# Attention scores by one 32-bit product per tile, and the join of the expert rows moved to VectorE

## The chip, the core and the metric

The kernel runs on one core of a Trainium2 chip. The metric is the time of one execution on the device in microseconds (us). The engines are TensorE (PE, with PEld for its weight loads), VectorE (DVE), ScalarE (ACT), GpSimd (POOL) and SyncE (SP, which here issues most DMAs).

## The reference

The input x is 2 x 512 tokens of 512 numbers. It is normalised (xn); then an attention with a window of 64 tokens and a mixture of experts are added to it.

```python
xn = _layernorm(x)
q = xn @ wq.T                      # 32 heads of 128
k, v = xn @ wk.T, xn @ wv.T        # 8 heads of 128, each shared by 4 query heads
s = q . k / sqrt(128), masked to 0 <= i - j < 64
o = softmax(s) @ v ;  attn = o @ wo.T
logits = xn @ W_gate + b_gate      # 8 experts, the best 2 of each token
y_e = relu(xn @ W_e + b_e) ;  ffn = mean of the 2 chosen
out = x + attn + ffn
```

## The kernel before

**Split operands.** Nearly every product is made with operands split in two: a value x is kept as hi (a copy of x in the type fp32r) and lo = x - hi. `product` (L1097) multiplies hi by hi, hi by lo and lo by hi, so that one product of 128 rows costs three weight loads and three passes of the columns. ScalarE makes the hi part (a copy), VectorE or GpSimd the lo part (a subtraction). GpSimd does it for all weights in the loop (`lo`, L478).

**Passes and steps.** After a prologue (normalisation, routing, all of v, q and k of the first head group) there are 8 passes, one for each key head g with its 4 query heads. A pass has 10 steps (`a_pass` on TensorE, L1270; the same step numbers on the other engines). Step s below 8 makes the scores of unit s (128 tokens, 4 tiles of 128 x 96); step s from 1 to 8 transposes the probabilities of unit s - 1 (L1300) and multiplies them with v (`heads`, L1251); step s from 2 on adds unit s - 2 to the output (`output_hi`, `output_lo`, L1231 and L1244). Into the steps are laid 10 "items" (`ITEMS`, L34), each a projection of 128 x 512 that makes k or one of the four q heads of half the tokens, and the products of up to three expert tiles (`Y_STEP`, L42: tile 0 at step 2, tile 1 at step 4, tile 2 at step 7; the last pass has only two tiles). The order of work on each engine is written out by hand; engines meet at semaphores.

**Scores.** For each tile TensorE issues q_hi against the keys' hi and lo side by side (192 columns, L1287) and q_lo against the keys' hi (96 columns, L1289). VectorE adds the mask to the small sums (L1032, L1034 or L1038), then adds the main sums (L1041), takes the maximum (L1046); ScalarE makes the exponentials (L743); VectorE divides by their sum (L1070, L1072). TensorE transposes the result, ScalarE and VectorE split it into pT_hi (L733) and pT_lo (L1053), and `heads` waits for pT_lo.

**Items.** TensorE writes an item into one of two PSUM banks. ScalarE copies the hi part (L625, L627) and VectorE subtracts it for the lo part (`item`, L805, operations at L811 and L814); the bank is free, and the q or k ready, when VectorE is done (`item_out`). At steps 0, 1 and 8 VectorE takes an item before the scores of the step.

**Expert rows.** GpSimd gathers 128 rows of xn (`gather`, L543), each split in two planes of 16 bits; SP turns them with a transposing DMA (L318); ScalarE joins the planes (`rows_joined`, L712: L716 writes every second 16-bit element, L718 the others, both into the tile `planes[1]`, and signals `x_joined`); then it copies the whole into PSUM (p_y, L723) and into xgT_hi (L724), and VectorE makes xgT_lo from p_y (L1003). `JOIN_STEP` (L40) puts the joins at steps 2 and 5 and, for the next pass, step 8; `X_STEP` (L41) puts L723 and L724 at steps 9, 3 and 5.

**Who waits for `x_joined`.** SP waits for it before it loads e1b, and before the load of q0 and the next transposing DMA (L401, L409). GpSimd waits for it in `gather` (L547): the gather of tile 0 of the next pass needs the join of tile 2 of this pass. In GpSimd's order (L563) this gather stands between the scatter of tile 1 (`add(g, 1)`) and the two lo parts of the weights of tile 2, e2a and e2b (L482), which the expert product of step 7 needs.

```python
                if not last:
                    gather(g + 1, 0)
                    for name in ("e2a", "e2b"):
                        lo(name, split_count(g, name, last))
                    add(g, 2)
```

Of the kernel before, what the change touches and what calls it, by code (L numbers as in the profile page):

```python
# [11 lines left out]
HG = 4  # L12
# [28 lines left out]
X_STEP = {1: 0, 3: 1, 5: 2}  # L41
# [58 lines left out]
def build(nc, x, wq, wkv, wo, wg, bg, we, be, out):  # L100
# [14 lines left out]
    with ctx:  # L115
# [16 lines left out]
        kT_both = sb("kT", [P, 2, NB, KCOLS], f32r)  # L132
        kT = kT_both[:, 0, :, :], kT_both[:, 1, :, :]
# [3 lines left out]
        qT = pair("qT", [P, NB, NQ, HG, QB])  # L137
        w_v = w_e, w_o
        v_new = [h[:, 1, :, :, :].rearrange("p j h q -> p (j h q)").rearrange("p (s n) -> p s n", s=VS) for h in qT]
# [69 lines left out]
        p_main, p_small = p_scores[:, :, 0, 0:KW], p_scores[:, :, 1, 0:KW]  # L209
# [26 lines left out]
        item_mm, item_hi, item_out = sem("item_mm"), sem("item_hi"), sem("item_out")  # L236
        s_mm, s_masked, s_read, s_max = sem("s_mm"), sem("s_masked"), sem("s_read"), sem("s_max")
# [208 lines left out]
        def _(pool):  # L446
# [148 lines left out]
        def _(act):  # L595
            for signal in (p_exp, pt_hi, o_hi, x_joined, x_hi, y_relu):
                act.sem_inc(signal, FREE)
# [21 lines left out]
            def item(g, half, i):  # L619
                kind, n = ITEM[i]  # L620
                b = half % 2
                act.wait_ge(item_mm, nth(g, half, i) + 1)
                src = p_item[(half * NI + i) % 2]
                if kind == "k":
                    nc.scalar.copy(kT[0][:, b, W:KCOLS], src[:, :]).then_inc(item_hi, 1)  # L625
                else:
                    nc.scalar.copy(qT[0][:, b, :, n, :],  # L627
                                   src[:, :].rearrange("p (j q) -> p j q", j=NQ)).then_inc(item_hi, 1)
# [83 lines left out]
            def rows_joined(g, c, last):  # L712

                act.wait_ge(xt_in, g * (16 * MP) + 16 * (c + 1))
                joined = planes[1][:, :].rearrange("p (a c h) -> p a c h", a=KC, h=2)
                nc.scalar.copy(joined[:, :, :, 0], xgT_planes[:, 0:KC, :]).then_inc(x_low, 1)  # L716
                act.wait_ge(x_low, g * MP + c + 1)
                nc.scalar.copy(joined[:, :, :, 1], xgT_planes[:, KC:2 * KC, :]).then_inc(x_joined, 1)  # L718

            def rows_hi(g, c):  # L720

                act.wait_ge(x_joined, tile(g, c) + 1)
                nc.scalar.copy(p_y[:, :], whole)  # L723
                nc.scalar.copy(xgT[0][:, :, :].rearrange("p k c -> p (k c)"), whole).then_inc(x_hi, 1)  # L724

            def a_step(g, s, last):
# [30 lines left out]
                if tile_at(JOIN_STEP, s, last) is not None:  # L757
                    rows_joined(g, JOIN_STEP[s], last)
# [20 lines left out]
                if s == T and not last:  # L779
                    rows_joined(g + 1, 0, False)  # L780
# [4 lines left out]
            rows_joined(0, 0, False)  # L785
# [9 lines left out]
        def _(dve):  # L795
            for signal in (s_masked, s_read, s_max, p_inv, p_norm, pt_lo, o_lo, out_acc, x_lo, y_bias):
                dve.sem_inc(signal, FREE)
# [6 lines left out]

            def item(g, half, i):  # L805
                kind, n = ITEM[i]
                b = half % 2
                src = p_item[(half * NI + i) % 2]
                dve.wait_ge(item_hi, nth(g, half, i) + 1)
                if kind == "k":  # L810
                    nc.vector.tensor_tensor(kT[1][:, b, W:KCOLS], src[:, :], F(kT[0])[:, b, W:KCOLS],  # L811
                                            ALU.subtract).then_inc(item_out, 1)
                else:
                    nc.vector.tensor_tensor(qT[1][:, b, :, n, :], src[:, :].rearrange("p (j q) -> p j q", j=NQ),  # L814
                                            F(qT[0])[:, b, :, n, :], ALU.subtract).then_inc(item_out, 1)
# [167 lines left out]
            item(0, 0, 0)  # L983
# [5 lines left out]
            for i in range(1, NI):  # L989
                item(0, 0, i)  # L990
# [28 lines left out]
            def a_pass(g, last):  # L1019
                for s in range(STEPS):  # L1020
                    mine = items_in(s, last)
                    ahead = int(s in ITEM_AHEAD)
                    for half, i in mine[:ahead]:
                        item(g, half, i)
                    if s < T:

                        dve.wait_ge(s_mm, unit(g, s + 1))
                        dve.wait_ge(pt_mm, unit(g, max(s - 1, 0)))
                        scores = pr[:, s % 2, :, :]
                        if s % TB == 0:  # L1030

                            nc.vector.scalar_tensor_tensor(scores[:, 0:2, :], p_small[:, 0:2, :], SCALE, mask[:, 0:2, :],  # L1032
                                                           ALU.mult, ALU.add)
                            nc.vector.scalar_tensor_tensor(scores[:, 2:4, :], p_small[:, 2:4, :], SCALE,  # L1034
                                                           mask[:, 2:3, :].to_broadcast([P, 2, KW]),
                                                           ALU.mult, ALU.add).then_inc(s_masked, 1)
                        else:
                            nc.vector.scalar_tensor_tensor(scores, p_small, SCALE, mask[:, 2:3, :].to_broadcast([P, 4, KW]),  # L1038
                                                           ALU.mult, ALU.add).then_inc(s_masked, 1)
# [3 lines left out]
                        if light(s - 1, last):  # L1043
                            heads_lo(g, s - 1)
                        dve.wait_ge(s_read, unit(g, s + 1))
                        nc.vector.tensor_reduce(nmax[:, s % 2, :], scores, AX.X, ALU.max, negate=True).then_inc(s_max, 1)  # L1046
                    if s >= T and light(s - 1, last):
                        if s > T:
                            dve.wait_ge(out_mm, unit(g, T - 1))
                        heads_lo(g, s - 1)  # L1050
                    if 1 <= s <= T:
                        dve.wait_ge(pt_hi, unit(g, s))
                        nc.vector.tensor_tensor(pT[1][:, :, :, :].rearrange("p j h q -> p (j h q)"), p_pt[:, :],  # L1053
# [299 lines left out]
```

## Time and profile before

| | |
|---|---|
| median of 3 runs | 666.65 us (666.08 to 666.73) |
| profiled execution | 667.78 us; span of its instructions 666.0 us |
| busy: weight loads, DVE, ACT, POOL | 84%, 59%, 58%, 45% of the span |
| chain of work that ended last | PE 84%, DVE 6%, ACT 5%, issue 3%, DMA 1% |
| mean granted TensorE clock | 0.995 |

Busy time of TensorE is laid over by pipelining: a matmul of 512 columns is shown as some 0.39 us, but the next starts sooner. What a matmul costs is therefore read from one start to the next. A time in square brackets at the end of a row is the time the engine was idle before it, with what ended the wait.

### The profile page before, as it was taken

The numbers are of one execution on the slowest core, as the hardware profiler recorded it, in microseconds if no ns is written. First come the engines' busy times: TensorE is split into PE (matmuls) and PEld (weight loads), VectorE is DVE, ScalarE is ACT, GpSimd is POOL, SyncE is SP. The second block draws the span as 40 slices with busy tenths as digits, with TensorE's granted clock in tenths as the row PEclk, the third lists the DMA queues.
The fourth block names the chain that finished last, engine by engine and source line by source line (L and its number), as shares of the span: only waits on it lengthen the run. The fifth ranks groups of instructions, "written<-read, shape, count | busy, mean of one in ns | idle before, by whom it ended". The sixth has DMA issues, their size and how long they took to land.

```text
span 666.0 us, 11320 instructions
## 1 busy us (share of the span) xinstructions
PE 655.6 (98%) x3516; PEld 560.4 (84%) x3516; DVE 395.1 (59%) x772; ACT 387.6 (58%) x974; POOL 301.4 (45%) x281
## 2 busy tenths in 40 slices
PE   8999989999999999999999999999999999999997
PEld 8888878888888888888888888888888888888886
DVE  6746355653776467653766467644776367644685
ACT  4562277734785357834784358735883468635743
POOL 3172164620774256720763255721763265622625
PEclk9999989999999999999999999999999999999999
DMA  8766955516483358526492458516691558516525
GB/s 294 284 254 260 268 151 150 157 30 199 132 230 68 88 177 214 146 33 213 136 218 51 101 197 211 128 31 201 156 211 39 126 185 205 122 31 202 112 67 203
DMA packets 89154, 104.60 MB, mean 157 GB/s; under 512 B 30128, under 2 KB 60848, under 8 KB 89136
## 3 DMA queue, kind: packets, MB, share of 16 engines
q1 hardware_dynamic: 83360, 89.96, 45.1%
q0 software_dynamic: 5776, 14.42, 11.2%
q8 instruction: 9, 0.15, 0.1%
q14 instruction: 9, 0.07, 0.0%
HBM read 77.09 MB, written 21.23 MB: 148 GB/s over the span
## 4 chain that ended last, share of the span: by engine, by line
PE 84%; DVE 6%; ACT 5%; issue 3%; DMA 1%; SPq 0%; ACTq 0%; DVEq 0%
PE p_item L1103 23%; PE p_out L1241 17%; PE p_y L1103 10%; PE p_out L1247 9%; PE p_o L1103 7%; PE p_item L1148 5%; PE p_scores L1287 5%; PE p_pt L1300 4%; PE p_scores L1289 2%; ACT w_e_hi L617 2%; DMA stage<-in_wkv 1%; DVE ring L1041 1%; ACT ring L743 1%; ACT qT_hi L627 1%; DVE nmax L1046 1%
## 5 line engine op out<-in xcount | busy, mean ns | idle before, releaser
L482 POOL TENSOR_TENSOR w_e_lo<-stage,w_e_hi 128x1024 fp32r<-128x1024 f32 x46 | 114.3, 2603 | 134.0 <-ACT w_e_hi L617 133.9
L743 ACT ACTIVATE ring<-ring,nmax 128x96 f32<-128x96 f32 x256 | 92.9, 365 | 52.5 <-DVE nmax L1046 52.2
L1103 PE MATMUL p_item<-xT_hi,w_q_hi 128*128 128x512 f32 x256 | 103.6, 405 | 0.0
L1103 PE MATMUL p_item<-xT_hi,w_q_lo 128*128 128x512 f32 x256 | 100.0, 391 | 0.0
L1103 PE MATMUL p_item<-xT_lo,w_q_hi 128*128 128x512 f32 x256 | 100.0, 390 | 0.0
L1241 PE MATMUL p_out<-w_o_hi,oT_hi 128*128 128x512 f32 x252 | 99.2, 394 | 0.0
L1241 PE MATMUL p_out<-w_o_lo,oT_hi 128*128 128x512 f32 x252 | 98.2, 390 | 0.0
L814 DVE TENSOR_TENSOR qT_lo<-p_item,qT_hi 128x512 fp32r<-128x512 f32 x64 | 44.2, 691 | 72.1 <-ACT qT_hi L627 72.1
L488 POOL TENSOR_TENSOR carry<-iota_e 128x1 f32<-128x1 f32 x69 | 17.6, 255 | 139.0 <-ACT y L766 116.6
L997 DVE TENSOR_TENSOR acc<-p_out,acc 128x512 f32<-128x512 f32 x63 | 43.2, 686 | 49.0 <-PE p_out L1247 49.0
L1247 PE MATMUL p_out<-w_o_hi,oT_lo 128*128 128x512 f32 x252 | 67.5, 389 | 0.0
L769 ACT CAST oT_hi<-p_o 128x512 fp32r<-128x512 f32 x64 | 37.3, 584 | 45.5 <-PE p_o L1103 45.5
L733 ACT CAST pT_hi<-p_pt 128x512 fp32r<-128x512 f32 x64 | 37.7, 590 | 43.9 <-PE p_pt L1300 43.9
L1103 PE MATMUL p_o<-pT_hi,v 128*128 128x256 f32 x256 | 57.5, 287 | 3.9 <-DVE pT_lo L1053 3.5
L1014 DVE TENSOR_TENSOR oT_lo<-p_o,oT_hi 128x512 fp32r<-128x512 f32 x64 | 44.1, 689 | 27.0 <-ACT oT_hi L769 24.8
L1287 PE MATMUL p_scores<-kT,qT_hi 128*128 128x192 f32 x256 | 59.9, 305 | 0.0
L1289 PE MATMUL p_scores<-kT,qT_lo 128*128 128x96 f32 x256 | 58.1, 233 | 0.0
L1103 PEld LDWEIGHTS p_item<-xT_hi,w_q_lo 128*128 128x128 f32 x256 | 48.1, 188 | 10.8
L1247 PEld LDWEIGHTS p_out<-w_o_hi,oT_lo 128*128 128x128 f32 x252 | 47.2, 188 | 9.9
L1241 PEld LDWEIGHTS p_out<-w_o_lo,oT_hi 128*128 128x128 f32 x252 | 47.3, 188 | 9.6
L1103 PEld LDWEIGHTS p_item<-xT_lo,w_q_hi 128*128 128x128 f32 x256 | 48.3, 189 | 8.4
L1241 PEld LDWEIGHTS p_out<-w_o_hi,oT_hi 128*128 128x128 f32 x252 | 47.3, 188 | 9.5
(185 smaller groups left out, 1524.1 us busy)
## 6 DMA issues: line engine op xcount, KB each, us to landing
stage<-in_we SPq DMA_DIRECT2D x46, 512.0 KB, 4.6
stage<-in_wq SPq DMA_DIRECT2D x16, 512.0 KB, 5.4
v<-v_rows SPq DMA_DIRECT2D x32, 256.0 KB, 3.2
stage<-in_wo SPq DMA_DIRECT2D x16, 512.0 KB, 7.1
be_b<-in_be SPq DMA_DIRECT2D x23, 256.0 KB, 3.8
v_rows<-qT_hi SPq DMA_DIRECT2D x16, 256.0 KB, 2.1
v_rows<-qT_lo SPq DMA_DIRECT2D x16, 256.0 KB, 2.8
v<-v_rows SPq DMA_DIRECT2D x32, 128.0 KB, 3.1
```

The source lines that it names most:

```text
L482: nc.gpsimd.tensor_tensor(lo_ap, staged(name), F(hi_ap), ALU.subtract).then_inc(w_split, 1)
L733: nc.scalar.copy(pT[0][:, :, :, :].rearrange("p j h q -> p (j h q)"), p_pt[:, :]).then_inc(pt_hi, 1)
L743: e = nc.scalar.activation(pr[:, s % 2, c, :], pr[:, s % 2, c, :], ACT.Exp, bias=nmax[:, s % 2, c:c + 1], scale=1.0, accum_out=rsum[:, s % ...
L769: nc.scalar.copy(oT[0][:, :, :].rearrange("p h (c q) -> p c h q", c=4), p_o[:, :].rearrange("p (c h q) -> p c h q", c=4, h=HG)).then_inc(o ...
L814: nc.vector.tensor_tensor(qT[1][:, b, :, n, :], src[:, :].rearrange("p (j q) -> p j q", j=NQ), F(qT[0])[:, b, :, n, :], ALU.subtract).then ...
L997: nc.vector.tensor_tensor(acc[:, u, :], src[:, :], acc[:, u, :], ALU.add).then_inc(out_acc, 1)
L1014: nc.vector.tensor_tensor(oT[1][:, :, :].rearrange("p h (c q) -> p c h q", c=4), p_o[:, :].rearrange("p (c h q) -> p c h q", c=4, h=HG), F ...
L1103: ins = nc.tensor.matmul(out_ap, a, b, start=(n == 1), stop=(n == 3 * len(terms)))
L1241: nc.tensor.matmul(output_bank(u, last)[:, :], oT[0][:, h, :], w_o[n][:, h, :], start=(h + n == 0), stop=False)
L1247: ins = nc.tensor.matmul(output_bank(u, last)[:, :], oT[1][:, h, :], w_o[0][:, h, :], start=False, stop=(h == HG - 1))
L1287: nc.tensor.matmul(p_scores[:, c, :, 0:KW], q_hi, kT_both[:, :, b, keys], start=True, stop=False, skip_group_check=True)
L1289: ins = nc.tensor.matmul(p_scores[:, c, 1, 0:KW], q_lo, kT[0][:, b, keys], start=False, stop=True, skip_group_check=True)
```

## The change

The scores come from one product of unsplit 32-bit q and k per tile. q and k are kept once, in fp32; ScalarE's copy of an item is all that is left of it, and signals `item_out`. VectorE's `item`, the second score operation (L1041) and the semaphores s_masked and item_hi go. The low part of v in the prologue gets a tile of its own (v_low), as it lay in the low half of q. The two copies of the join move from ScalarE to the end of VectorE's steps 2, 5 and 8 (behind `heads_lo`), with a wait for xgT_hi of the tile before. The copy into p_y (L723) goes; VectorE reads `planes[1]` instead. xgT_hi and xgT_lo of tile 2 move from step 5 to step 6. TensorE's expert product waits for `y_relu`. VectorE's passes are written as ScalarE's are (step 0 of the next pass at the end of the loop's body), in the same order of steps.

```diff
-X_STEP = {1: 0, 3: 1, 5: 2}
+X_STEP = {1: 0, 3: 1, 6: 2}
...
-        kT_both = sb("kT", [P, 2, NB, KCOLS], f32r)
-        kT = kT_both[:, 0, :, :], kT_both[:, 1, :, :]
+        kT = sb("kT", [P, NB, KCOLS])
...
-        qT = pair("qT", [P, NB, NQ, HG, QB])
+        qT = sb("qT", [P, NB, NQ, HG, QB])
+        v_low = sb("v_low", [P, VS, DM], f32r)
...
-                nc.gpsimd.memset(F(kT[0])[:, b, 0:W], 0.0)
-                nc.gpsimd.memset(F(kT[1])[:, b, 0:W], 0.0)
+                nc.gpsimd.memset(kT[:, b, 0:W], 0.0)
...
-                    nc.scalar.copy(kT[0][:, b, W:KCOLS], src[:, :]).then_inc(item_hi, 1)
+                    nc.scalar.copy(kT[:, b, W:KCOLS], src[:, :]).then_inc(item_out, 1)
...
-            def rows_joined(g, c, last):
-
-                act.wait_ge(xt_in, g * (16 * MP) + 16 * (c + 1))
-                joined = planes[1][:, :].rearrange("p (a c h) -> p a c h", a=KC, h=2)
-                nc.scalar.copy(joined[:, :, :, 0], xgT_planes[:, 0:KC, :]).then_inc(x_low, 1)
-                act.wait_ge(x_low, g * MP + c + 1)
-                nc.scalar.copy(joined[:, :, :, 1], xgT_planes[:, KC:2 * KC, :]).then_inc(x_joined, 1)
-
             def rows_hi(g, c):
 
                 act.wait_ge(x_joined, tile(g, c) + 1)
-                nc.scalar.copy(p_y[:, :], whole)
+                act.wait_ge(y_mm, tile(g, c))
                 nc.scalar.copy(xgT[0][:, :, :].rearrange("p k c -> p (k c)"), whole).then_inc(x_hi, 1)
...
+            def rows_joined(g, c):
+
+                dve.wait_ge(xt_in, g * (16 * MP) + 16 * (c + 1))
+                dve.wait_ge(x_hi, tile(g, c))
+                joined = planes[1][:, :].rearrange("p (a c h) -> p a c h", a=KC, h=2)
+                nc.vector.tensor_copy(joined[:, :, :, 0], xgT_planes[:, 0:KC, :]).then_inc(x_low, 1)
+                dve.wait_ge(x_low, g * MP + c + 1)
+                nc.vector.tensor_copy(joined[:, :, :, 1], xgT_planes[:, KC:2 * KC, :]).then_inc(x_joined, 1)
...
-                    nc.vector.tensor_tensor(xgT[1][:, :, :].rearrange("p k c -> p (k c)"), p_y[:, :],
+                    nc.vector.tensor_tensor(xgT[1][:, :, :].rearrange("p k c -> p (k c)"), planes[1][:, :].bitcast(fp32),
...
-                            nc.vector.scalar_tensor_tensor(scores, p_small, SCALE, mask[:, 2:3, :].to_broadcast([P, 4, KW]),
-                                                           ALU.mult, ALU.add).then_inc(s_masked, 1)
-                        dve.wait_ge(s_masked, unit(g, s + 1))
-                        nc.vector.scalar_tensor_tensor(scores, p_main, SCALE, scores, ALU.mult, ALU.add
-                                                       ).then_inc(s_read, 1)
+                        nc.vector.scalar_tensor_tensor(scores, p_tiles, SCALE, mask[:, 2:3, :].to_broadcast([P, 4, KW]),
+                                                       ALU.mult, ALU.add).then_inc(s_read, 1)
...
+                if 1 <= s <= T and not light(s, last):
+                    heads_lo(g, s)
+                if tile_at(JOIN_STEP, s, last) is not None:
+                    rows_joined(g, JOIN_STEP[s])
+                if s == T and not last:
+                    rows_joined(g + 1, 0)
...
                     pe.wait_ge(x_lo, tile(g, c) + 1)
+                    pe.wait_ge(y_relu, tile(g, c))
...
-                            q_hi, q_lo = cut(qT, A, b, 4 * t + c, A, A)
                             keys = slice(j * W + i * QB, j * W + i * QB + KW)
-                            nc.tensor.matmul(p_scores[:, c, :, 0:KW], q_hi, kT_both[:, :, b, keys],
-                                             start=True, stop=False, skip_group_check=True)
-                            ins = nc.tensor.matmul(p_scores[:, c, 1, 0:KW], q_lo, kT[0][:, b, keys],
-                                                   start=False, stop=True, skip_group_check=True)
+                            ins = nc.tensor.matmul(p_scores[:, c, 0, 0:KW], qT[:, b, 4 * t + c, :, :], kT[:, b, keys],
+                                                   start=True, stop=True, skip_group_check=True)
```

## Rows read from the trace of the kernel before

**Rows 1.** The page: busy time of each engine, its share, its instructions.

```profile
PE 655.6 (98%) x3516; PEld 560.4 (84%) x3516; DVE 395.1 (59%) x772; ACT 387.6 (58%) x974; POOL 301.4 (45%) x281
```

**Rows 2.** Timeline, TensorE, scores of one unit: start us, us, instruction, idle before.

```profile
309.47 0.39 PE L1103 MATMUL p_item<-xT_hi,w_k_lo 128*128 128x512 f32 x1
309.69 0.25 PE L1287 MATMUL p_scores<-kT,qT_hi 128*128 128x192 f32 x1
...
310.52 0.46 PE L1103 MATMUL p_item<-xT_hi,w_q_hi 128*128 128x512 f32 x1
310.82 0.40 PE L1103 MATMUL p_item<-xT_lo,w_q_hi 128*128 128x512 f32 x1
```

**Rows 3.** Timeline, TensorE, prologue: the 8 unsplit 32-bit products of the routing.

```profile
45.49 1.90 PE L1197 MATMUL p_y<-fold,stage 128*128 128x8 f32 x16
47.24 0.47 PE L1148 MATMUL p_item<-w_e_hi,xT_hi 128*128 128x512 f32 x1
47.55 0.39 PE L1148 MATMUL p_item<-w_e_lo,xT_hi 128*128 128x512 f32 x1
```

**Rows 4.** Groups by line and shape, TensorE, 32-bit transposes: busy us, mean ns.

```profile
L1300 PE MATMUL p_pt<-ident,ring 128*128 128x128 f32 x256 | 40.3, 280 | 0.8 <-DVE ring L1072 0.8
```

**Rows 5.** Timeline, TensorE, steps 1 to 3 of the third pass.

```profile
243.09 0.47 PE L1103 MATMUL p_item<-xT_hi,w_q_hi 128*128 128x512 f32 x1
...
246.26 0.38 PE L1103 MATMUL p_o<-pT_hi,v 128*128 128x256 f32 x1 [0.16 <-DVE pT_lo L1053]
...
247.07 0.25 PE L1287 MATMUL p_scores<-kT,qT_hi 128*128 128x192 f32 x1
...
251.08 0.48 PE L1241 MATMUL p_out<-w_o_hi,oT_hi 128*128 128x512 f32 x1
...
255.87 0.48 PE L1103 MATMUL p_item<-xT_hi,w_q_hi 128*128 128x512 f32 x1
...
258.71 0.39 PE L1241 MATMUL p_out<-w_o_hi,oT_hi 128*128 128x512 f32 x1
```

**Rows 6.** Timeline, VectorE, step 1 of the same pass.

```profile
244.39 0.56 DVE L1041 SCALAR_TENSOR_TENSOR ring<-p_scores,ring 128x384 f32<-128x384 f32 x1
244.98 0.55 DVE L1046 TENSOR_REDUCE nmax<-ring 128x4 f32<-128x384 f32 x1
```

**Rows 7.** Timeline, TensorE, steps 1 and 2 of the first pass.

```profile
94.86 0.57 PE L1103 MATMUL p_o<-pT_hi,v 128*128 128x256 f32 x1 [2.91 <-DVE pT_lo L1053]
...
102.73 0.48 PE L1241 MATMUL p_out<-w_o_hi,oT_hi 128*128 128x512 f32 x1
```

**Rows 8.** Windows, first pass: length, busy us of each engine, PEclk, DMA share, GB/s.

```profile
95.00:98.00 3.00, 3.00 (x15) 3.00 (x15) 2.34 (x5) 1.77 (x6) 3.00 (x3) 0.50 1.02 282
```

**Rows 9.** Timeline, TensorE, steps 5 to 7 of the second pass.

```profile
202.24 0.28 PE L1103 MATMUL p_o<-pT_hi,v 128*128 128x256 f32 x1
...
202.95 0.25 PE L1287 MATMUL p_scores<-kT,qT_hi 128*128 128x192 f32 x1
...
210.44 0.25 PE L1287 MATMUL p_scores<-kT,qT_hi 128*128 128x192 f32 x1
...
211.66 0.48 PE L1103 MATMUL p_y<-w_e_hi,xgT_hi 128*128 128x512 f32 x1
```

**Rows 10.** Timeline, ScalarE, step 5 of the second pass.

```profile
201.37 0.77 ACT L718 COPY planes<-planes 128x512 uint16<-128x512 uint16 x1
```

**Rows 11.** Timeline, GpSimd, from that join on.

```profile
202.23 0.19 POOL L488 TENSOR_TENSOR carry<-iota_e 128x1 f32<-128x1 f32 x1 [1.81 <-ACT planes L718]
...
204.17 4.76 POOL L482 TENSOR_TENSOR w_e_lo<-stage,w_e_hi 128x1024 fp32r<-128x1024 f32 x2
```

**Rows 12.** Timeline, VectorE: the first operation behind `heads_lo` of step 6, second pass.

```profile
211.87 0.55 DVE L1038 SCALAR_TENSOR_TENSOR ring<-p_scores,mask 128x384 f32<-128x384 f32 x1
```

**Rows 13.** Groups by line and shape, VectorE: one input, both sides in SBUF.

```profile
L867 DVE TENSOR_SCALAR ring<-acc,mv,rs 128x512 f32<-128x512 f32 x8 | 4.0, 542 | 0.1
```

**Rows 14.** Groups by line and shape, ScalarE: the second copy of the join.

```profile
L718 ACT COPY planes<-planes 128x512 uint16<-128x512 uint16 x23 | 17.9, 777 | 0.7
```

More of the change, by code:

```diff
@@ L131, in build @@
         stage = sb("stage", [P, 4, 1024])
-        kT_both = sb("kT", [P, 2, NB, KCOLS], f32r)
-        kT = kT_both[:, 0, :, :], kT_both[:, 1, :, :]
+        kT = sb("kT", [P, NB, KCOLS])
         v_both = sb("v", [P, NB, 2, TB, 2, HD], f32r)
         v = v_both[:, :, 0, :, :, :], v_both[:, :, 1, :, :, :]
-        qT = pair("qT", [P, NB, NQ, HG, QB])
+        qT = sb("qT", [P, NB, NQ, HG, QB])
+        v_low = sb("v_low", [P, VS, DM], f32r)
         w_v = w_e, w_o
-        v_new = [h[:, 1, :, :, :].rearrange("p j h q -> p (j h q)").rearrange("p (s n) -> p s n", s=VS) for h in qT]
+        v_new = [qT[:, 1, :, :, :].rearrange("p j h q -> p (j h q)").rearrange("p (s n) -> p s n", s=VS).bitcast(f32r), v_low]
         ring_all = sb("ring", [P, 2 * 4 * KS + 2 * DM])
@@ L208, in build @@
         p_scores = ctx.enter_context(nc.psum_tensor("p_scores", [P, 4, 2, P], fp32))
-        p_main, p_small = p_scores[:, :, 0, 0:KW], p_scores[:, :, 1, 0:KW]
+        p_tiles = p_scores[:, :, 0, 0:KW]
         p_logit = [p_scores[:, 2 * h:2 * h + 2, :, :].rearrange("p a b n -> p (a b n)") for h in range(2)]
@@ L235, in build @@
         v_in = [sem("v_in0"), sem("v_in1")]
-        item_mm, item_hi, item_out = sem("item_mm"), sem("item_hi"), sem("item_out")
-        s_mm, s_masked, s_read, s_max = sem("s_mm"), sem("s_masked"), sem("s_read"), sem("s_max")
+        item_mm, item_out = sem("item_mm"), sem("item_out")
+        s_mm, s_read, s_max = sem("s_mm"), sem("s_read"), sem("s_max")
         p_exp, p_inv, p_norm = sem("p_exp"), sem("p_inv"), sem("p_norm")
@@ L595, in _ @@
         def _(act):
-            for signal in (p_exp, pt_hi, o_hi, x_joined, x_hi, y_relu):
+            for signal in (p_exp, pt_hi, o_hi, x_hi, y_relu):
                 act.sem_inc(signal, FREE)
@@ L624, in item @@
                 if kind == "k":
-                    nc.scalar.copy(kT[0][:, b, W:KCOLS], src[:, :]).then_inc(item_hi, 1)
+                    nc.scalar.copy(kT[:, b, W:KCOLS], src[:, :]).then_inc(item_out, 1)
                 else:
-                    nc.scalar.copy(qT[0][:, b, :, n, :],
-                                   src[:, :].rearrange("p (j q) -> p j q", j=NQ)).then_inc(item_hi, 1)
+                    nc.scalar.copy(qT[:, b, :, n, :],
+                                   src[:, :].rearrange("p (j q) -> p j q", j=NQ)).then_inc(item_out, 1)
             def v_hi_half(n):
@@ L778, in a_step @@
                     hi("k", arrived(g, "k"))
-                if s == T and not last:
-                    rows_joined(g + 1, 0, False)
                 if s > T and not last:
@@ L795, in _ @@
         def _(dve):
-            for signal in (s_masked, s_read, s_max, p_inv, p_norm, pt_lo, o_lo, out_acc, x_lo, y_bias):
+            for signal in (s_read, s_max, p_inv, p_norm, pt_lo, o_lo, out_acc, x_joined, x_lo, y_bias):
                 dve.sem_inc(signal, FREE)
@@ L803, in link @@
                 dve.wait_ge(dve_chain, chain[0])
[L805 to L815, printed above, removed]
             def v_lo_half(n):
@@ L982, in _ @@
                 v_lo_half(n)
-            item(0, 0, 0)
             dve.wait_ge(table_mm, 1)
@@ L988, in _ @@
             nc.vector.memset(pr_zero, 0.0)
-            for i in range(1, NI):
-                item(0, 0, i)
             def add_out(g, u, last):
@@ L1092, in _ @@
+            a_step(0, 0, False)
+            rows_joined(0, 0)
+            with dve.Fori(0, G - 1) as g:
+                for s in range(1, STEPS):
+                    a_step(g, s, False)
+                a_step(g + 1, 0, False)
+            for s in range(1, STEPS):
+                a_step(G - 1, s, True)
         @block.tensor
```

110 lines of the change are left out of this document (47 added, 63 removed).

## The prediction

> **What bounds the kernel now.** I read the page first: TensorE is busy for 98% of the span [rows 1], so VectorE and ScalarE, which the change relieves, can give time back only where TensorE waits for them. Busy time says little of a matmul's price, so I then read the timeline of TensorE from start to start: a product of 512 columns begins 0.22 us before the next one [rows 2], the items, outputs and expert products follow each other at that pace, and they wait for no buffer. Laid beside this pace, the eight passes have two kinds of holes that VectorE ends. In the first pass TensorE idles 2.91 us for pT_lo, and the clock it is then granted is 0.50, that is 1.2 GHz in place of 2.4, until shortly before the outputs of step 2 [rows 7, 8]. In each of the seven later passes the same wait at step 1 is short: the 12 products ahead of `heads` take 3.17 us where 12 others behind a transpose take 2.84, and `heads` itself 0.81 instead of 0.71 [rows 5, 9]. Everything else is TensorE at its pace.
>
> **The scores on TensorE.** Per tile go two weight loads and two runs of columns; in comes one product, which the 32-bit products of the routing show as two instructions (16 for 8 products) [rows 3]. Their price has no row at 96 columns, so I bound it. Now: 8 instructions take from 309.69 to 310.82 less one pace of 0.227, 0.90 us or 0.113 each. The routing's, with 8 columns: 45.49 to 47.55 less 0.227, 1.83 us for 16 or 0.115 each. With so few columns this is the weight load, and the scores of before stand at the same 0.113 with 96 to 192 columns: the load sets both. From above: a 32-bit transpose runs 128 columns per instruction in a modelled 280 ns, between 250 for 192 columns and 390 for 512 [rows 2, 4], so one instruction seems to pass its columns about twice; 192 column times are 0.085 us at 0.227 for 512, under the load. I take 0: the count of instructions stays 512 for the whole kernel, at one load each. The ends: 2 ns less each, -1 us, and the second rival below.
>
> **What VectorE and ScalarE lose.** VectorE loses the second score operation, 0.56 us a unit with 0.03 to the next dependent operation [rows 6], and the lo part of every item; ScalarE loses both copies of the join, 0.78 each [rows 14], and the copy into p_y. Nearly all of this lies beside TensorE's work and is worth nothing. It counts at the two holes.
> - Later passes: pT_lo comes behind the scores and the maximum of step 1, so it comes 0.59 us sooner for the removed operation and more for the item ahead of it. The loss there is 3.17 - 2.84 plus 0.81 - 0.71, 0.43 us, which is less than 0.59: it goes. 7 x 0.43 = 3.0 us.
> - First pass: ScalarE comes late to pT_hi because exponentials, weight casts, the join and the copy into p_y stand in one row in front. It loses 2 x 0.78 and the p_y copy, some 2.1 us, and its exponentials begin about 1 us sooner (VectorE's kT_lo and second score operation are gone). That is over the 2.91 us of idle time, and VectorE's join at the end of step 0 runs beside ScalarE's casts. Without the idle stretch there is nothing ahead of a fall of the clock, which was at full before it. From the first `heads` to the first output it takes 7.87 us, in a later pass 4.82 [rows 5, 7]: 3.05; the idle time beyond a later pass's 0.16 is 2.75; with the 0.43 that a later pass loses too, 6.2 us.
>
> Sum of the gains: 9.2 us. Next in line there are GpSimd's lo parts of the output weights, whose chain starts at ScalarE's cast behind the exponentials of step 0 and so comes about 1 us sooner as well.
>
> **What moves: the join.** It leaves the middle of ScalarE's steps 2, 5 and 8 for the end of VectorE's, behind `heads_lo`. Behind it on VectorE wait the scores of the next step, which have over 2 us before TensorE wants them. Who waits for `x_joined`:
> - Step 2: SP, with the load of q0 and the next transposing DMA behind it on the queue. Some 2 us later; the cast of q0 comes at step 4, more than 5 us behind the landing. 0.
> - Step 8: the join is through before ScalarE's item of step 9. 0.
> - Step 5: GpSimd's gather for the next pass, and behind it in GpSimd's order e2a and e2b, which the expert product of step 7 needs. Let E be the start of the scores of step 6, 202.95 [rows 9]. Today the join ends at 202.14, E - 0.81 [rows 10]; GpSimd starts at 202.23 and has e2b ready at 208.93 [rows 11], 6.79 us behind the join; TensorE starts the product at 211.66, E + 8.71 [rows 9], so 2.7 us are spare. After the change the join can start where the operation behind `heads_lo` starts today: 211.87 for the step boundary at 210.44, E + 1.43 [rows 9, 12]. Two copies of length d with 0.03 between them end at E + 1.46 + 2d. The spare time is gone.
>
> No row shows such a copy on VectorE. Nearest is the operation with one input, both sides in SBUF, 512 elements: 0.54 us [rows 13]; I take it, as the copy has the same shape. Ends: half of it, 0.27, and ScalarE's 0.78 for the same copy [rows 14]. With 0.54 the join ends at E + 2.54, e2b at E + 9.33, and with 0.13 for the hand-over (an estimate, near the 0.16 of [rows 5]) the product starts at E + 9.46: a new wait of 0.75 us at step 7. Seven passes have a tile 2: 5.3 us. With 0.27 it is 0.21 a pass, 1.5 us; with 0.78 it is 1.23, 8.6 us.
>
> The Trainium skill (VectorE: DVE Perf Modes, "The perf-mode tier table") lets a copy within SBUF run at two elements a cycle, and at four only where 16-bit elements lie packed; these are written two apart. With its fixed part of about 150 cycles at 0.96 GHz that is an estimated 0.42 us a copy, a wait of 0.51 us, and a sum 1.7 us lower. The trace has 0.54 for the operation that this rule would put at 0.42.
>
> **Small edits.** xgT_lo reads SBUF in place of PSUM, the same element count: 0. xgT_hi of tile 2 goes from step 5 to 6, and xgT_lo then ends some 1.7 us before step 7's product: 0; the late weights are later. The wait for `y_relu` is for the tile before, done steps earlier: 0. Two memsets in the prologue go beside TensorE's work: 0. ScalarE's copies of the items keep their shape, and the bank comes free sooner, for which nobody waits. v_low only changes an address.
>
> **Sum.** 667.78 of the profiled execution - 9.2 + 5.3 = 663.9; the median of the runs shown is 1.13 below that execution, so **662.7**. With the ends of d: 658.9 and 666.0.
>
> **Rivals.**
> 1. The gain stays whole: the join is no later for GpSimd than its spare time allows (copies of 0.16 us or less, or a VectorE that reaches the end of step 5 sooner). 666.65 - 9.2 = 657.4. Against it: `heads_lo` waits for the products of the same boundary E, which no relief of VectorE moves. 16%.
> 2. Slower: the weight load no longer covers the columns. Where one instruction of the 32-bit product passes its columns four times, 384 column times are 0.170 us against 0.113, 512 times: +29 us. Two groups of scores between E and step 7 then add 0.9 us, which also swallows the new wait: 666.65 - 9.2 + 29 = 686. It decides from about 0.131 us an instruction (9.2 over 512). For it: no row has more than 8 columns in such a product. Against: the transposes [rows 4]. 15%. The Trainium skill (FP8 and Floating Point Precision, "TensorE Precision Notes") names four passes through the array for a true 32-bit product. As four loads, that would be 0.45 us a tile, and 57 us in all; [rows 3] has two loads a product, so it can be only two passes in each.
> 3. The first hole stays: pT_lo is held by something else, say VectorE's join in front of its scores of step 1, long enough for TensorE to idle and the clock to fall. Without the 6.2: 668.9. Against it: by my reckoning pT_lo is over 1 us early. 9%.
> 4. That it doesn't do what it says: q and k would still be split. The diff removes those subtractions. Under 1%.
>
> **Numbers.** Forecast 54%, rivals 16, 15 and 9, the rest for mixtures. A measurement can tell 0.2%, 1.33 us, from no change. Faster (under 665.3): most of the forecast's own range, rival 1 and some mixtures, 69%. The same: the end with slow copies and mixtures, 11%. Slower (over 668.0): rivals 2 and 3 and the rest, 20%. The range from 656.6 to 668.9 takes in rival 1, the ends of d and the edge of rival 3, and leaves rival 2 out.
>
> **What would show it.** Right: 512 score instructions of 96 columns starting 0.11 us apart; no fall of the clock near 95 us; `heads` of step 1 right behind its item; a wait of TensorE before the expert product of step 7 ended by GpSimd's w_e_lo, whose first instruction follows a VectorE copy. Wrong: scores that start further apart, a step 7 without a wait, or a wait of step 3's scores for VectorE's join.

## The result, and the profile after

The changed kernel takes **714.06 us** (median of 4 runs, 713.09 to 715.84); the kernel before, on the same chip, 666.37 (665.16 to 666.73). The ratio is 1.072, with a 95% interval of 1.070 to 1.075: it is slower, by 47.7 us. The profiled execution took 714.54 us, its span 712.8.

I read the page and the mean granted clock first; the page rows are busy time, share of the span and instructions of each engine, and below them the granted clock in 40 slices.

```profile
PE 676.7 (95%) x3516; PEld 576.1 (81%) x3516; DVE 396.7 (56%) x674; ACT 341.5 (48%) x905; POOL 303.6 (43%) x279
...
PEclk9999999999999998999899999999899998999989
```

TensorE has as many instructions as before but is busy for 95% of a longer span [rows 1: 98%], and the granted clock falls again and again. VectorE has 98 instructions fewer than before and is busy no less (395.1 us before): some of its operations have become long.

**What went as forecast.** The timeline of TensorE: the scores of one unit, then steps 1 and 2 of the first pass, then step 1 of a later pass.

```profile
91.32 0.28 PE L1081 MATMUL p_o<-pT_hi,v 128*128 128x256 f32 x1
...
96.11 0.50 PE L1219 MATMUL p_out<-w_o_hi,oT_hi 128*128 128x512 f32 x1
...
322.31 1.02 PE L1265 MATMUL p_scores<-kT,qT 128*128 128x96 f32 x8
...
323.44 0.39 PE L1081 MATMUL p_item<-xT_lo,w_q_hi 128*128 128x512 f32 x1
...
329.91 0.48 PE L1081 MATMUL p_item<-xT_hi,w_q_hi 128*128 128x512 f32 x1
...
332.76 0.28 PE L1081 MATMUL p_o<-pT_hi,v 128*128 128x256 f32 x1
...
333.48 1.03 PE L1265 MATMUL p_scores<-kT,qT 128*128 128x96 f32 x8
```

Four 32-bit products are 8 instructions, and from the first of them to the second product behind them it takes 1.13 us, as in [rows 2]: less one pace of 0.227 that is 0.90 us, 0.113 an instruction, the same as before. In the first pass it takes 4.79 us from `heads` to the output, against 7.87 in [rows 7] and the 4.82 that the prediction took as the goal. In a later pass the 12 products of step 1 take 2.85 and `heads` 0.72, with no wait between them; [rows 5] had 3.17 and 0.81.

**Where the time went.** The waits of TensorE, sorted by what ended them (us in total, times, longest), name the place:

```profile
PE p_o L1081 <- DVE pT_lo L1026: 21.6, 8, 2.7
PE p_y L1081 <- DVE xgT_lo L983: 5.5, 7, 0.8
```

The first row is one wait in each of the eight passes. The timeline of TensorE from step 2 to step 3 of the fourth pass shows it and what follows; the stretch of step 2 at the top is the measure of the normal pace.

```profile
339.43 1.08 PE L1225 MATMUL p_out<-w_o_hi,oT_lo 128*128 128x512 f32 x4
340.35 0.28 PE L1081 MATMUL p_o<-pT_hi,v 128*128 128x256 f32 x1
...
341.06 1.03 PE L1265 MATMUL p_scores<-kT,qT 128*128 128x96 f32 x8
341.93 0.60 PE L1276 MATMUL p_pt<-ident,ring 128*128 128x128 f32 x4
342.29 0.48 PE L1081 MATMUL p_item<-xT_hi,w_q_hi 128*128 128x512 f32 x1
...
345.12 0.39 PE L1219 MATMUL p_out<-w_o_hi,oT_hi 128*128 128x512 f32 x1
...
346.94 1.07 PE L1225 MATMUL p_out<-w_o_hi,oT_lo 128*128 128x512 f32 x4
350.72 0.39 PE L1081 MATMUL p_o<-pT_hi,v 128*128 128x256 f32 x1 [2.72 <-DVE pT_lo L1026]
...
352.25 2.02 PE L1265 MATMUL p_scores<-kT,qT 128*128 128x96 f32 x8 [0.55 <-ACT qT L626]
354.06 1.06 PE L1276 MATMUL p_pt<-ident,ring 128*128 128x128 f32 x4
354.77 0.78 PE L1081 MATMUL p_y<-w_e_hi,xgT_hi 128*128 128x512 f32 x1
...
359.44 0.39 PE L1219 MATMUL p_out<-w_o_hi,oT_hi 128*128 128x512 f32 x1
```

From start to start, the disturbed stretch against the normal one: the low outputs 3.78 us against 0.92, `heads` 1.53 against 0.71, the scores 1.81 against 0.87, the transposes 0.71 against 0.36, twelve products 4.67 against 2.83. That is 6.8 us, and the wait for pT_lo is less than half of it. `heads` still ran at full clock (1.00 from 351.0 to 351.5); its 0.8 us more is for the most part a second wait, 0.55, for ScalarE's q. The rest is TensorE after the waits. The window from 351.9 to 358.7 (length, busy time of each engine, granted clock, DMA share, GB/s) shows why:

```profile
351.90:358.70 6.80, 6.45 (x21) 5.65 (x22) 5.00 (x11) 5.28 (x15) 1.71 (x2) 0.50 0.93 291
```

The granted clock is 0.50 there, the level of 1.2 GHz. Before it fell, at 351.87, TensorE had worked at full clock, stood for 2.72 us, worked for about 1 us and begun to stand again; [rows 8] had shown 0.50 behind a wait of 2.91. Such a stretch comes with the wait in all eight passes, for 6.83 us in five of them and for 3.41 in three, so the pass shown is one of the dearer ones.

What held pT_lo is in the timeline of VectorE at the end of step 2, with that of GpSimd for the same microseconds below it:

```profile
342.43 0.69 DVE L994 TENSOR_TENSOR oT_lo<-p_o,oT_hi 128x512 fp32r<-128x512 f32 x1 [0.55 <-ACT oT_hi L758]
343.04 0.70 DVE L975 COPY planes<-planes 128x512 uint16<-128x512 uint16 x1
343.77 5.27 DVE L977 COPY planes<-planes 128x512 uint16<-128x512 uint16 x1
348.94 0.54 DVE L1014 SCALAR_TENSOR_TENSOR ring<-p_scores,mask 128x384 f32<-128x384 f32 x1
```

```profile
343.44 5.29 POOL L482 TENSOR_TENSOR w_e_lo<-stage,w_e_hi 128x1024 fp32r<-128x1024 f32 x2
...
372.82 0.19 POOL L488 TENSOR_TENSOR carry<-iota_e 128x1 f32<-128x1 f32 x1 [7.89 <-DVE planes L977]
...
374.74 4.76 POOL L482 TENSOR_TENSOR w_e_lo<-stage,w_e_hi 128x1024 fp32r<-128x1024 f32 x2
```

The second copy of the join lasts 5.27 us and ends 0.31 us after GpSimd's two subtractions (348.73). Behind it in VectorE's order stand the scores, the maximum and pT_lo of step 3. All instances of the two copies and of xgT_lo together (ns: least, median, most):

```profile
L975 DVE COPY planes<-planes x23: 449/452/710, 85.5 to 667.3; 128x512 uint16<-128x512 uint16 x23
...
L977 DVE COPY planes<-planes x23: 459/466/5287, 86.0 to 668.0; 128x512 uint16<-128x512 uint16 x23
...
L983 DVE TENSOR_TENSOR xgT_lo<-planes,xgT_hi x23: 679/1073/3699, 90.8 to 677.0; 128x512 fp32r<-128x512 f32 x23
```

Undisturbed, a copy takes 0.45 or 0.46 us and xgT_lo 0.68. The last row leads to the second wait of TensorE, at step 7: xgT_lo of tile 2 (now with both inputs in SBUF) starts at 376.37 on VectorE, lasts 3.69 us beside the last two subtractions of the GpSimd rows above, and TensorE waits 0.79 us for it before the expert product at 380.12. Other operations of VectorE, which read PSUM, keep their time beside GpSimd: oT_lo takes 0.69 us at 335.10, in the middle of GpSimd's subtractions for the output weights (332.00 to 337.20).

**Theory.** A copy of VectorE from SBUF to SBUF, and an operation of VectorE with two inputs in SBUF, are held while GpSimd runs its subtractions on SBUF. The Trainium skill (SBUF — State Buffer, "SBUF: two separate sides") states such a rule: VectorE and GpSimd share a pair of ports, and an operation of VectorE in a mode that uses both ports, or with two inputs in SBUF, locks out GpSimd or is locked out by it for a whole instruction. The trace shows the hold; at step 2 it is longer than one instruction, as 5.27 us is two. In the first pass the same copy is held for one only:

```profile
86.01 2.49 DVE L977 COPY planes<-planes 128x512 uint16<-128x512 uint16 x1
```

```profile
85.74 2.43 POOL L482 TENSOR_TENSOR w_e_lo<-stage,w_e_hi 128x1024 fp32r<-128x1024 f32 x1 [14.10 <-ACT w_e_hi L616]
...
88.14 2.60 POOL L482 TENSOR_TENSOR w_e_lo<-stage,w_e_hi 128x1024 fp32r<-128x1024 f32 x1
```

It ends at 88.50, 0.33 us behind the first subtraction (88.17), while GpSimd's second has begun at 88.14. **Rivals**: the 32-bit scores cost the time; the copies are slow by themselves (16-bit elements stored two apart, or the transfers at that time); any access of VectorE to SBUF is held.

### The profile page after: what moved, and what is told of

It reads as the page before. It is cut to its first block, busy times and chain, and to the rows that moved or that the text cites. A ratio compares the mean times of both kernels' runs of the same rounds, so it can differ in the third digit from the quotient of the medians.

```text
span 712.8 us, 11154 instructions
## 1 busy us (share of the span) xinstructions
PE 676.7 (95%) x3516; PEld 576.1 (81%) x3516; DVE 396.7 (56%) x674; ACT 341.5 (48%) x905; POOL 303.6 (43%) x279
## 4 chain that ended last, share of the span: by engine, by line
PE 72%; DVE 10%; issue 10%; ACT 7%; DVEq 0%; ACTq 0%; POOL 0%; POOLq 0%
PE p_item L1081 25%; PE p_y L1081 10%; PE p_out L1219 10%; PE p_scores L1265 6%; PE p_out L1225 5%; PE p_item L1126 5%; PE p_o L1081 4%; ACT ring L734 4%; DVE xgT_lo L983 4%; PE p_pt L1276 3%; ACT oT_hi L758 1%; DVE planes L975 1%; DVE nmax L1019 1%; DVE ring L1014 1%; ACT qT L626 1%
## 5 line engine op out<-in xcount | busy, mean ns | idle before, releaser
L1265 PE MATMUL p_scores<-kT,qT 128*128 128x96 f32 x512 | 72.9, 289 | 3.0 <-ACT qT L626 3.0
L1265 PEld LDWEIGHTS p_scores<-kT,qT 128*128 128x128 f32 x512 | 69.5, 207 | 6.1 <-issue 4.1
L1081 PEld LDWEIGHTS p_o<-pT_hi,v 128*128 128x128 f32 x256 | 44.9, 194 | 27.2 <-DVE pT_lo L1026 25.0
L626 ACT COPY qT<-p_item 128x512 f32<-128x512 f32 x64 | 36.9, 577 | 43.6 <-PE p_item L1081 43.6
L1026 DVE TENSOR_TENSOR pT_lo<-p_pt,pT_hi 128x512 fp32r<-128x512 f32 x64 | 43.9, 686 | 23.3 <-ACT pT_hi L724 22.8
```

Of the source, the lines that this page charges most:

```text
L626: nc.scalar.copy(qT[:, b, :, n, :], src[:, :].rearrange("p (j q) -> p j q", j=NQ)).then_inc(item_out, 1)
L1081: ins = nc.tensor.matmul(out_ap, a, b, start=(n == 1), stop=(n == 3 * len(terms)))
L1265: ins = nc.tensor.matmul(p_scores[:, c, 0, 0:KW], qT[:, b, 4 * t + c, :, :], kT[:, b, keys], start=True, stop=True, skip_group_check=True)
```

## The experiments

**One half of the change at a time.** Scores alone: the join and the copy into p_y are on ScalarE again, and xgT_lo reads p_y, as before. Join alone: the scores split as before.

```diff
 e1_scores_only, against the changed kernel
-                nc.vector.tensor_copy(joined[:, :, :, 0], xgT_planes[:, 0:KC, :]).then_inc(x_low, 1)
+                nc.scalar.copy(joined[:, :, :, 0], xgT_planes[:, 0:KC, :]).then_inc(x_low, 1)
...
+                nc.scalar.copy(p_y[:, :], whole)
 e2_join_only, against the kernel before
-                nc.scalar.copy(joined[:, :, :, 0], xgT_planes[:, 0:KC, :]).then_inc(x_low, 1)
+                nc.vector.tensor_copy(joined[:, :, :, 0], xgT_planes[:, 0:KC, :]).then_inc(x_low, 1)
...
-                nc.scalar.copy(p_y[:, :], whole)
```

> The 32-bit scores alone; the join, the copy into p_y and xgT_lo out of p_y stay as before, on ScalarE. Theory (VectorE's operations between two SBUF tensors are held while GpSimd runs its subtractions): the scores are free and the two holes that VectorE used to end are gone, so about 657 us (666.4 less 9.2), at least 655 and at most 662; no wait for pT_lo over 1 us at step 3. Rival (the scores cost the time, through the clock or a dearer product): 705 to 714 us, with the wait at step 3 still there.

> The split scores of before, with the join on VectorE, the copy into p_y gone and xgT_lo reading the planes. Theory: eight holes at step 3 of about 6.4 us each and seven at step 7 of about 1 us come on top of before: 666.4 + 51 + 7 = 724 us, 715 at least, since the first pass may lose its hole as ScalarE has less to do; the second copy of the join at step 2 lasts over 4 us in each pass. Rival (the scores cost the time): 660 to 668 us.

Scores alone: 660.23 us, ratio to before 0.990 (0.988 to 0.992). Join alone: 733.07, ratio 1.100 (1.098 to 1.103). The scores are cleared; the join brings the loss. The join alone cost 9 us more than I expected. Its waits suggest where: its VectorE also makes the lo part of q, for which TensorE now waits too.

```profile
PE p_o L1107 <- DVE pT_lo L1048: 28.9, 9, 4.8
PE p_scores L1292 <- DVE qT_lo L801: 7.6, 8, 1.3
PE p_y L1107 <- DVE xgT_lo L999: 5.5, 7, 0.8
```

Nine waits for pT_lo, not eight: the hole of the first pass [rows 7] is still there, at 4.8 us, as the two copies of the first join are held too (1.67 and 2.50 us beside GpSimd's subtractions for tile 0). In the run with the scores alone, where ScalarE still joins, that hole is gone: the scores are enough to close it.

**GpSimd's work taken away, the copies left.** The two subtractions for the second expert tile cover 32 of 1,024 columns.

```diff
                 for name in ("e1a", "e1b"):
-                    lo(name, split_count(g, name, last))
+                    lo(name, split_count(g, name, last), 32)
```

> The changed kernel, with GpSimd's two subtractions for the weights of the second expert tile cut from 1,024 columns to 32 each; the low parts of the other columns are left out. Every transfer and every copy of the join stays. Theory: the second copy of the join at step 2 falls from 5.27 to about 0.46 us, the wait at step 3 goes in all eight passes, 714 - 51 = 663 us (659 to 667). Rival (the transfers on the queues, or the 16-bit stores two apart, slow the copy): the copy stays near 5 us and the time at 710 to 714.

667.10 us, ratio 1.001 (1.000 to 1.002), which is 0.1 us above the range that I gave. The second copy (here L979) has a median of 0.465 us, and TensorE has no wait for pT_lo left; its most, 2.486, is one instance in the first pass, for which TensorE does not wait. The transfers and the 16-bit stores are the same and innocent. What remains is the other wait:

```profile
L979 DVE COPY planes<-planes x23: 459/465/2486, 87.4 to 627.8; 128x512 uint16<-128x512 uint16 x23
...
PE p_y L1083 <- DVE xgT_lo L985: 5.5, 7, 0.8
```

**The copies moved, nothing taken away.** All three joins ahead of `heads_lo` (oT_lo).

```diff
+                if tile_at(JOIN_STEP, s, last) is not None:
+                    rows_joined(g, JOIN_STEP[s])
+                if s == T and not last:
+                    rows_joined(g + 1, 0)
                 if 1 <= s <= T and not light(s, last):
                     heads_lo(g, s)
-                if tile_at(JOIN_STEP, s, last) is not None:
-                    rows_joined(g, JOIN_STEP[s])
-                if s == T and not last:
-                    rows_joined(g + 1, 0)
```

> The changed kernel, with the join of VectorE ahead of oT_lo in steps 2, 5 and 8 in place of behind it; nothing else. GpSimd's subtractions of step 2 begin at 343.4 in the profiled pass and the join can then start near 341.9. Theory: both copies are through before GpSimd begins, 0.46 us each, the wait at step 3 goes, and the join of step 5 comes 0.6 us sooner for GpSimd as well: 658 to 665 us. Rival (something in the copies themselves or the transfers at that time): a copy of some 5 us stays, 710 us or more.

**659.09 us**, ratio 0.989 (0.987 to 0.991): the same instructions as the changed kernel, 55 us faster. VectorE at step 2 of the fourth pass, with GpSimd's row of the same place below it:

```profile
323.04 0.45 DVE L975 COPY planes<-planes 128x512 uint16<-128x512 uint16 x1
323.53 0.47 DVE L977 COPY planes<-planes 128x512 uint16<-128x512 uint16 x1
```

```profile
324.90 5.33 POOL L482 TENSOR_TENSOR w_e_lo<-stage,w_e_hi 128x1024 fp32r<-128x1024 f32 x2
```

Both copies are through 0.9 us before GpSimd starts. Of TensorE's waits for VectorE one is left within the passes, 0.8 us at the end of the last.

**The two waits apart.** First the join ahead in step 2 alone; then, in addition, ScalarE's copy into p_y is back and xgT_lo reads PSUM.

```diff
 e5_ahead_step2, against the changed kernel
+                if s == 2:
+                    rows_joined(g, 1)
                 if 1 <= s <= T and not light(s, last):
                     heads_lo(g, s)
-                if tile_at(JOIN_STEP, s, last) is not None:
+                if s > 2 and tile_at(JOIN_STEP, s, last) is not None:
 e6_step2_py, in addition
-                    nc.vector.tensor_tensor(xgT[1][:, :, :].rearrange("p k c -> p (k c)"), planes[1][:, :].bitcast(fp32),
+                    nc.vector.tensor_tensor(xgT[1][:, :, :].rearrange("p k c -> p (k c)"), p_y[:, :],
```

> The changed kernel with the join ahead of oT_lo in step 2 alone; in steps 5 and 8 it stays behind it. Theory: the hole at step 3 goes as with all three joins moved (659.1), and the wait at step 7 stays, 7 x about 1.07 us by the run with short subtractions: 666.6 us (665 to 668), with xgT_lo at step 6 near 3.7 us. Rival (the join's place in steps 5 and 8 does not matter): 659 us.

> As the run with the join ahead in step 2 alone, and in addition ScalarE again copies the rows into p_y and xgT_lo reads them there, in PSUM. Theory A (the wait at step 7 is xgT_lo, held because both its inputs lie in SBUF): xgT_lo falls to 0.69 us, the wait is then ended by w_e_lo, which in the changed kernel was complete about 0.3 us after TensorE was ready, and the time is 659.1 + 7 x 0.3 to 0.6 = 661 to 663 us. Theory B (the step that the prediction priced: GpSimd's weights are late by 0.59 us or more, and where xgT_lo reads does not matter): 664 to 667 us.

666.41 us (ratio 1.000, 0.999 to 1.002) and 663.26 (0.995, 0.994 to 0.997). The wait at step 7 in the one, then in the other:

```profile
PE p_y L1083 <- DVE xgT_lo L983: 5.5, 7, 0.8
```

```profile
PE p_y L1083 <- POOL w_e_lo L482: 2.2, 7, 0.3
```

With xgT_lo out of PSUM (0.69 us in all 23 instances) the wait is ended by GpSimd's w_e_lo, as the prediction had it. Theory A named the releaser and the length of the wait; the time is 0.3 us above its range. From run to run the medians give the price of each step: from 659.09, with all joins ahead, 4.17 more (7 x 0.60) with the joins of steps 5 and 8 behind `heads_lo` and xgT_lo out of PSUM; 3.15 more (7 x 0.45) with xgT_lo held; and 47.65 more (8 x 5.96) with the join of step 2 behind `heads_lo`, which is the changed kernel's 714.06. The first price is the least certain: from the last run below, 660.04, it is 3.22 (7 x 0.46).

**How long is the hold?** GpSimd's two subtractions in eight pieces, back to back; and, in another kernel, whole but with a wait of GpSimd for its own end behind each.

```diff
 e8_pieces
-                nc.gpsimd.tensor_tensor(lo_ap, staged(name), F(hi_ap), ALU.subtract).then_inc(w_split, 1)
+                for i in range(4):
+                    at = slice(i * 256, (i + 1) * 256)
+                    ins = nc.gpsimd.tensor_tensor(lo_ap[:, at], staged(name)[:, at], F(hi_ap)[:, at], ALU.subtract)
+                ins.then_inc(w_split, 1)
 e10_link (one piece)
+                pool.wait_ge(w_split, count)
```

> The changed kernel with each of GpSimd's two subtractions of step 2 cut into four of 256 columns, back to back without a wait between them; same columns in all. Theory A (VectorE gets its turn at the next boundary between two of GpSimd's instructions): the second copy lasts at most some 1.2 us, the hole at step 3 goes, and the time is about 667 us. Theory B (VectorE gets no turn as long as GpSimd's next instruction is ready, so that the copy is held through all of them): the copy lasts 5.3 us or a little more, and the time is 714 to 725 us.

> The changed kernel with one wait more: in step 2 GpSimd waits for the end of its first subtraction (and of its second) before it issues what follows, so that its next instruction is not ready the moment the first one ends. Theory A (VectorE gets its turn where GpSimd has nothing ready): the second copy lasts until the first subtraction ends, 2.4 to 2.9 us in place of 5.27; the wait of 2.70 us for pT_lo at step 3 shrinks by about 2.6 us, too little is left for the clock to fall, and the time is that of the run with the join ahead in step 2 alone, 666.4 us (666 to 669). Theory B (VectorE is held until GpSimd has nothing left to do at all): the copy stays at 5 us or more and the time at 714 us or more.

In pieces: 719.68 us, ratio 1.080 (1.077 to 1.083). The copy is held through all eight, on VectorE and GpSimd:

```profile
347.35 6.07 DVE L986 COPY planes<-planes 128x512 uint16<-128x512 uint16 x1
```

```profile
347.02 6.08 POOL L490 TENSOR_TENSOR w_e_lo<-stage,w_e_hi 128x256 fp32r<-128x256 f32 x8
```

With the waits: 678.38, ratio 1.017 (1.014 to 1.019). VectorE's copy gets in where GpSimd waits:

```profile
332.39 2.96 DVE L987 COPY planes<-planes 128x512 uint16<-128x512 uint16 x1
```

```profile
332.06 2.96 POOL L490 TENSOR_TENSOR w_e_lo<-stage,w_e_hi 128x1024 fp32r<-128x1024 f32 x1
335.17 2.38 POOL L490 TENSOR_TENSOR w_e_lo<-stage,w_e_hi 128x1024 fp32r<-128x1024 f32 x1 [0.16 <-POOL w_e_lo L490]
```

So theory A of this run holds for the hold (one subtraction, not two), but not for the time, which I had put at 666 to 669: the waits left, 0.4 us for pT_lo and up to 0.6 for ScalarE's q in each of eight passes, still cost 12 us over the 666.41 of the kernel with the join ahead in step 2. The timeline agrees: from the first output product of step 2 to that of step 3 it takes 8.95 us in the pass shown (333.74 to 342.69), against 7.50 with the joins ahead (333.86 to 341.36), 1.45 more, and eight times that is 11.6. The mean granted clock of this run is 1.000, against 0.969 in the changed kernel.

**Which operations are held?** The same join, written as a reduction over one element.

```diff
-                nc.vector.tensor_copy(joined[:, :, :, 1], xgT_planes[:, KC:2 * KC, :]).then_inc(x_joined, 1)
+                nc.vector.tensor_reduce(joined[:, :, :, 1], xgT_planes[:, KC:2 * KC, :].unsqueeze(3), AX.X, ALU.max).then_inc(x_joined, 1)
```

> The changed kernel, join in its place, but both copies of it written as a reduction of VectorE over an axis of one element (a maximum), with the same input and output. Theory (only the copy, and an operation with two inputs in SBUF, need what GpSimd holds; the reduction of the scores, 384 elements with one input in SBUF, takes its 0.55 us beside GpSimd): each takes 0.65 to 0.75 us in all places, the hole at step 3 goes, and step 7 waits 0.4 us longer than in the changed kernel: 659.1 + 7 x 1.5 = 670 us (665 to 672). Rival (any operation of VectorE between two tensors in SBUF, or one that stores 16-bit elements two apart, is held): it stays at 5 us, 712 us or more.

670.48 us, ratio 1.006 (1.004 to 1.008). The reduction takes 0.75 us at step 2, in the same place that held the copy, while GpSimd's subtractions run (328.57 to 333.88); over all 23 instances it takes 0.735 to 0.756.

```profile
328.94 0.75 DVE L977 TENSOR_REDUCE planes<-planes 128x512 uint16<-128x512 uint16 x1
```

```profile
328.57 5.31 POOL L482 TENSOR_TENSOR w_e_lo<-stage,w_e_hi 128x1024 fp32r<-128x1024 f32 x2
```

The rival that any operation between SBUF tensors is held falls, and so does the store two apart. What GpSimd's subtractions shut out here is this operation written as a copy, and the subtraction with its second input in SBUF.

**Both cures together.** All joins ahead, and xgT_lo out of p_y.

```diff
 e7_ahead_py: e4_join_ahead, and
-                act.wait_ge(y_mm, tile(g, c))
+                nc.scalar.copy(p_y[:, :], whole)
...
-                    nc.vector.tensor_tensor(xgT[1][:, :, :].rearrange("p k c -> p (k c)"), planes[1][:, :].bitcast(fp32),
+                    nc.vector.tensor_tensor(xgT[1][:, :, :].rearrange("p k c -> p (k c)"), p_y[:, :],
```

> The changed kernel with all three joins ahead of oT_lo and xgT_lo reading p_y again: nothing of VectorE's that TensorE waits for is held by GpSimd. Theory: no wait for GpSimd or xgT_lo is left, the same 659 us as with the joins moved alone (657.5 to 660.5), since xgT_lo's long times at step 6 had cover there. Rival (the held xgT_lo still costs something at the moved joins): 656 to 657 us.

660.04 us, ratio 0.990 (0.987 to 0.992): no different from the joins ahead alone. A held xgT_lo costs nothing where TensorE wants it later. The kernel with the joins ahead, 659.09, beats the one before and the changed one; scores alone, at 660.23, cannot be told from it, so no run shows a gain from the join on VectorE.

## Why the prediction was wrong

- **Scores, cost on TensorE 0: right.** 0.113 us an instruction before and after. Rival 2 (a dearer 32-bit product) is out.
- **The holes of [rows 5, 7], 9.2 us: right in kind, too large in size.** Both are gone, the one in the first pass by the scores alone, without the 2.1 us of ScalarE's that the prediction counted for it. The three kernels in which TensorE waits for nothing that is held (scores alone, joins ahead, both cures) are 6.5 to 7.7 us faster than before. A part of what is missing is the clock: the prediction read its fall in the first pass from one execution, and not every execution has it in full. Of 39 executions of the kernel before, run beside the experiments, 9 have a mean granted clock of 1.000 and take 664.2 to 665.7 us; 11 have 0.994 or 0.995, as the profiled one, and take 666.8 to 668.8. In the profiled one the clock is 0.50 for 6.83 us, which costs an estimated 3.4 us. In the profiled executions of before and of the kernel with the joins ahead, from the first scores to the last low outputs:

```profile
81.37 0.25 PE L1287 MATMUL p_scores<-kT,qT_hi 128*128 128x192 f32 x1
...
661.75 0.61 PE L1247 MATMUL p_y<-w_o_hi,oT_lo 128*128 128x512 f32 x2
```

```profile
82.10 0.58 PE L1265 MATMUL p_scores<-kT,qT 128*128 128x96 f32 x4
...
653.81 0.39 PE L1225 MATMUL p_y<-w_o_hi,oT_lo 128*128 128x512 f32 x1
```

  580.38 us against 571.71, 8.7 us less in the passes, with the whole fall of the clock in the first and none in the second. The first scores start 0.7 us later in the second; in the ten kept profiles with 32-bit scores they start between 80.87 and 82.29, to both sides of 81.37, so no run shows that the change moves them.
- **The price of a copy, 0.54 with ends of 0.27 and 0.78: right for an undisturbed one.** It is 0.45 and 0.46; the estimate of 0.42 from the Trainium skill (VectorE: DVE Perf Modes, "The perf-mode tier table") was nearer than the row that I preferred.
- **The new wait at step 7, 5.3 us: right in kind where nothing is held.** In the changed kernel itself xgT_lo ends that wait (0.79 us), and not w_e_lo. With copies of 0.46 the prediction's own formula gives 9.33 - 2 x 0.08 + 0.13 - 8.71 = 0.59 us a pass. The kernel with xgT_lo out of p_y and the join of step 5 left in its place loses 0.46 to 0.60 a pass, released by w_e_lo, 3.2 to 4.2 us in all. At 663.26 us it is within 0.6 us of the 662.7 that was forecast for the whole change, and that is partly luck: gain and wait were both put too high, and the errors cancel.
- **The failing step: "What moves", step 2, and "Small edits", xgT_lo.** The prediction let the scores of the next step wait behind the join because they "have over 2 us", and asked for step 2 only who waits for `x_joined`. For copies of 0.46 us that room is enough: with the short subtractions, step 3 has no wait. It put a price on VectorE's copy from rows in which nothing ran against it, and never asked what GpSimd does during those microseconds: at step 2 it runs its two subtractions for the second expert tile, behind which the copy is held for some 5.27 us in every pass. That was costed at 0 and measured at 47.7 us; xgT_lo, "the same element count: 0", measured 3.2. The price's upper end, 0.78, came from ScalarE, which GpSimd does not hold: beside GpSimd's subtractions of the first pass its two copies take 0.78 and 0.79.
- **Rival 3** had the right mechanism (pT_lo late behind VectorE's join, TensorE idle, the clock down), but in the first pass alone and once, at 668.9. Eight of them, in step 3, are the result. The prediction's last line of what would show it wrong, a wait of step 3's scores for VectorE's join, is what came: VectorE's work on these scores stood behind the join, and TensorE waited for the pT_lo behind it.

## What to carry to other kernels

When an operation is moved to VectorE, lay GpSimd's timeline beside the new place: a copy within SBUF like this one, or an operation with two inputs in SBUF, had its own duration only where GpSimd ran no subtraction on SBUF. Else it lasted until the running subtraction ended, and in the worst places until the last of an unbroken row of them. Other operations of GpSimd were not tested one by one; beside its scatter (342.35 to 343.97) the first copy took 0.70 us in place of 0.45. Then ask what stands behind it in VectorE's order, as that waits too. An earlier place (0.9 us ahead of GpSimd here), an input in PSUM, or another form of the same operation (a reduction, 0.75 us for 0.46) each take the hold away.

## What the runs showed of the hardware that I had not expected

- A hold need not end where an instruction of GpSimd ends. At step 2 eight subtractions back to back held the copy for 6.07 us; one stop of GpSimd of 0.16 us let it in after 2.96. The Trainium skill (SBUF — State Buffer, "SBUF: two separate sides") speaks of a whole instruction; at steps 2 and 7 it was the whole unbroken row, and the measurement decides. Elsewhere in the changed kernel one instruction was all: the copy of the first pass (2.49 us), and xgT_lo at step 1 of the later passes, 1.07 to 1.18 us (169.75 to 170.82, behind a subtraction that ends at 170.28, with the next begun at 170.22). What decides between the two stays open.
- Two writings of one operation differ: the copy of 512 16-bit elements takes 0.46 us and is held, the reduction over one element takes 0.74 to 0.76 and is not.
- A wait of TensorE costs more than its idle time. With xgT_lo out of PSUM and 0.31 us idle at step 7, the product starts 0.92 us behind the start of the transposes (206.80 after 205.88); without a wait it is 0.36 (342.29 after 341.93), so the wait costs 0.56, since the idle time is counted from the modelled end of the transposes, 0.60 behind their start. A wait of 2.7 us at step 3 cost 6.0 on average, with the clock at 0.50 behind it.
